# ELU as the sum of an exponential and a rectified line, and the residual as a product with the identity, in the first stage of a graph network

**Profiler page.** How to read it: one execution, slowest core, us unless ns; L and a number is a source line. 1 busy time by engine, 2 the same in 40 slices (tenths; PEclk the granted TensorE clock), 3 DMA queues, 4 the chain that set the end, 5 groups by cost and what they waited for, 6 DMA issues and landing times. The chain is left out here.

```text
span 4547.5 us, 59418 instructions
## 1 busy us (share of the span) xinstructions
PE 3553.4 (78%) x14977; PEld 2216.8 (49%) x14977; DVE 3385.6 (74%) x10483; ACT 2202.8 (48%) x4450; POOL 3131.7 (69%) x2777
## 2 busy tenths in 40 slices
PE   5687777756777566669998999999699678687975
PEld 3465565643444466534444555555344367564321
DVE  7777888765666588846654888888698689797964
ACT  1366666642433377723336777777233322123732
POOL 1378878757777488767764888888567568362557
PEclk9888989888999788879998999999899889898988
DMA  3344444433333367644442444433334278694853
GB/s 91 97 126 115 123 123 123 119 100 84 96 95 97 96 200 206 200 114 139 139 134 92 132 131 132 133 130 121 105 122 129 89 224 250 151 195 144 272 188 113
DMA packets 463646, 621.80 MB, mean 137 GB/s; under 512 B 71541, under 2 KB 220204, under 8 KB 463308
## 3 DMA queue, kind: packets, MB, share of 16 engines
q1 hardware_dynamic: 402700, 534.09, 38.0%
q0 software_dynamic: 54912, 83.37, 8.8%
q10 hardware_dynamic: 5696, 0.55, 0.1%
HBM read 402.95 MB, written 218.46 MB: 137 GB/s over the span
## 5 line engine op out<-in xcount | busy, mean ns | idle before, releaser
L1180 PE MATMUL ps<-big,Whh 128*128 128x512 f32 x1176 | 537.9, 594 | 0.5 <-ACT big L1385 0.5
L697 PE MATMUL ps<-W2b,hid 128*128 128x128 f32 x1568 | 249.5, 326 | 197.7 <-DVE rN L882 197.7
L1600 PE MATMUL ps<-big,We 128*128 128x512 f32 x800 | 357.0, 599 | 8.8 <-DVE big L1750 4.3
L697 PEld LDWEIGHTS ps<-W2b,hid 128*128 128x128 f32 x1568 | 236.7, 236 | 234.9 <-issue 233.1
L1180 PEld LDWEIGHTS ps<-big,Whh 128*128 128x128 f32 x1176 | 213.2, 191 | 214.6 <-issue 211.8
L1213 POOL TENSOR_TENSOR big<-big 128x512 f32<-128x512 f32 x196 | 247.9, 1284 | 71.5 <-ACT big L1207 71.5
L712 ACT ACTIVATE hid<-ps,b 128x512 f32<-128x512 f32 x196 | 134.0, 686 | 299.6 <-PE ps L690 289.4
L594 POOL DMA_INDIRECT me<-node_tab,ix x208 | 217.4, 1045 | 72.3 <-issue 52.5
L1750 DVE SCALAR_TENSOR_TENSOR big<-r2N,zN 128x512 f32<-128x512 f32 x400 | 253.8, 686 | 9.6 <-ACT zN L1661 5.6
L601 POOL DMA_INDIRECT meta<-me,rank_ix x208 | 214.0, 1029 | 63.1 <-issue 60.6
L1198 DVE SCALAR_TENSOR_TENSOR big<-ps,bhh,hid 128x512 f32<-128x512 f32 x196 | 146.4, 747 | 139.6 <-ACT hid L1191 135.8
(11 more groups left out here) (403 smaller groups left out, 10864.8 us busy)
## 6 DMA issues: line engine op xcount, KB each, us to landing
xN<-x_tab SPq DMA_DIRECT2D x196, 256.0 KB, 3.3
h_tab<-yN SPq DMA_DIRECT2D x124, 256.0 KB, 2.4
krow<-key_row SPq DMA_DIRECT2D x100, 256.5 KB, 4.4
agg<-in_xt SPq DMA_DIRECT2D x98, 256.0 KB, 3.3
big<-x_tab SPq DMA_DIRECT2D x98, 256.0 KB, 3.2
x_tab<-hid SPq DMA_DIRECT2D x98, 256.0 KB, 3.5
agg<-x_tab SPq DMA_DIRECT2D x98, 256.0 KB, 2.8
x_tab<-zN SPq DMA_DIRECT2D x98, 256.0 KB, 2.0
```

Source lines behind the costliest of these rows:

```text
L697: last = nc.tensor.matmul(OUT0[:, spans[j]], hid1[g % 2][:, c, spans[j]], W2b[:, c, :], start=(c == 0), stop=(c == 1))
L1180: last = nc.tensor.matmul(bank[:, :], Whh[:, l, c * D:(c + 1) * D], h, start=True, stop=not both)
L1600: last = nc.tensor.matmul(MS[:, :], We[:, l * NTYPE + t, :], masked[g % 2][:, t, :], start=(t == 0), stop=(t == NTYPE - 1))
```

**Old kernel.**

| | us |
|---|---|
| median of 3 runs | 4545.39 (4541.1 to 4553.61) |
| profiled execution, its own time | 4549.65 |
| span of the profiled execution | 4547.5 |
| busy over the span: TensorE | 3553.4 (78%) |
| vector engine | 3385.6 (74%) |
| GpSimd | 3131.7 (69%) |
| ScalarE | 2202.8 (48%) |
| vector engine busy between 60 and 200 us (the histogram) | 124.0 of 140 |
| last `residual1` of this stage starts at | 983.8 |

**Reference program.**

```python
def _L0_gnn_ref(x, edge_index, edge_attr, u, batch, W1a, b1a, W1b, b1b, W2a, b2a, W2b, b2b):
    ...
    agg = summed / jnp.maximum(counts, 1.0)[:, None]      # 0 for a node without edges
    z = jnp.concatenate([x, agg], axis=1)
    return jax.nn.elu(z @ W2a + b2a) @ W2b + b2b          # 128 -> 256 -> 128
...
x = _layernorm(x + _L0_gnn_ref(x, ...), axis=-1)
```

**Change tried.** ELU(v) was computed as max(v, min(exp(v), 1) - 1), with two steps of the vector engine. Now it is relu(v) + min(exp(v), 1), which is ELU(v) + 1: ScalarE writes exp(v) and relu(v), and one step of the vector engine joins them. The surplus 1 is taken out by subtracting the column sums of W2b from the output bias, once, in the set-up. The rows of x are no longer loaded nor given the bias; `out0` adds x by a product of the transposed tile with the identity in the same accumulation, and `residual1` adds the constant bias tile. The hidden activations have three buffers instead of two, the hidden product two banks instead of three, the output two instead of one, the transposed input seven buffers instead of four, and the steps from the second product on come one dense step later.

```diff
@@ -219,6 +219,7 @@
         Wf = sb("Wf", [P, 2, HID])
         b0 = sb("b0", [P, 10])
         b2b_bc = sb("b2b_bc", [P, J, D])
+        b2b_less = sb("b2b_less", [P, J, D])
         WL1 = sb("WL1", [P, D])
         Wp = sb("Wp", [P, D])
         bp = sb("bp", [P, 1])
@@ -257,6 +258,7 @@
         xb = [sb(f"xb{u}", [P, J, D]) for u in range(2)]
         hid2 = [[sb(f"hid{q}{u}", [P, 2, GR]) for u in range(2)] for q in range(2)]
         hid = hid2[0]
+        hid3 = [sb(f"hid_c{u}", [P, 2, GR]) for u in range(2)]
         agg = [sb(f"agg{u}", [P, 2, GR]) for u in range(2)]
         r2N = [sb(f"r2N{u}", [P, J, D]) for u in range(2)]
         norm_bufs = [[[sb(f"{n}_{k}{u}", [P, J, w]) for u in range(2)] for n, w in
@@ -434,12 +436,15 @@
 
                 dve.wait_ge(wf_p, 1)
                 nc.vector.tensor_tensor(b0[:, 6:8], b0[:, 4:6], B[0][:, 0:2], ADD).then_inc(floats, 1)
+                for j in range(J):
+                    last = nc.vector.tensor_tensor(b2b_less[:, j, :], b2b_bc[:, j, :], H[1][0][:, 0:D], SUB)
+                last.then_inc(floats, 1)
                 dve.wait_ge(tpe, 3)
                 nc.vector.tensor_copy(me[:, :, 0:3].rearrange("p t f -> p f t"), ef[:, 0:3, :]).then_inc(floats, 1)
                 nc.vector.tensor_copy(ix[:, IX_SRC, :], ef[:, 0, :]).then_inc(floats, 1)
                 nc.vector.tensor_copy(ix[:, IX_DST, :], ef[:, 1, :]).then_inc(floats, 1)
                 nc.vector.memset(inv_e[:, :], 1.0).then_inc(floats, 1)
-                dve.wait_ge(floats, 6)
+                dve.wait_ge(floats, 7)
 
             @block.tensor
             def _(pe):
@@ -459,6 +464,8 @@
                             for q in range(2):
                                 last = nc.tensor.matmul(B[0][:, c:c + 1], W2a[:, 1 + q, c * P:(c + 1) * P], b0[:, 2 + q:3 + q],
                                                         start=(q == 0), stop=(q == 1))
+                        for c in range(2):
+                            last = nc.tensor.matmul(H[1][0][:, 0:D], ones[:, :], W2b[:, c, :], start=(c == 0), stop=(c == 1))
                         last.then_inc(wf_p, 1)
                     nc.tensor.transpose(PS[f % 2][:, 0:ET], raw_f[0:ET, f, :], ident[0:ET, 0:ET]).then_inc(tp, 1)
 
@@ -466,9 +473,9 @@
 
         ph = Phase()
         (hoth, histd, cum, tot, off, offs, start_, tabs, own_d, has_d, map_d, hot, hotT, looked, counted, based, eqd, radd, base_w, ranked,
-         hidd, expd, tmin, elud, xbd, y1d, r1d, st1d, mvd, epsd, powd, shd, x1d) = ph.sems(33)
+         hidd, reld, elud, xbd, y1d, r1d, st1d, mvd, epsd, powd, shd, x1d) = ph.sems(32)
         tab_st, mv_set, squared, squared_hi, hot_hi = ph.sems(5)
-        rows_in, x_in, xt_in, o1 = ph.sems(2), ph.sems(3), ph.sems(4), ph.sems(3)
+        rows_in, xt_in, o1 = ph.sems(2), ph.sems(7), ph.sems(3)
         noted, stored = gat_a, sca_a
 
 
@@ -496,14 +503,13 @@
         COUNT, LOOK = PS[0:2], PS[2:4]
 
 
-        HB, OUT0 = [PS[4], PS[5], PS[7]], PS[6]
-        xd = [*x2N[0], spare_x]
-        xt = [agg[u][:, h, :] for u in range(2) for h in range(2)]
-        hid1 = hid2[0]
+        HB, OUT0 = PS[4:6], PS[6:8]
+        xt = [*(agg[u][:, h, :] for u in range(2) for h in range(2)), *(flat(t) for t in (*x2N[0], spare_x))]
+        hid1, above = [*hid2[0], hid3[0]], [*hid2[1], hid3[1]]
         r1, x1, st1 = rN, [*yN, x2N[1][0]], norm_bufs[0][0]
         bias = [b0[:, 4 + h:5 + h] for h in range(2)]
         spans = [slice(j * P, (j + 1) * P) for j in range(J)]
-        LAST = NG + 5
+        LAST = NG + 6
 
         def moment(q):
             return mvq[q][:, 0:2 * J].rearrange("p (j m) -> p j m", j=J)
@@ -554,27 +560,18 @@
                         sp.dma_start(hi_bc[k], raw_rows[k, i * GR:(i + 1) * GR].partition_broadcast(P)).then_inc(rows_in[k], 16)
                         sp.dma_start(key_bc[k][:, :], raw_rows[2 + k, i * GR:(i + 1) * GR].partition_broadcast(P)).then_inc(rows_in[k], 16)
 
-                def load_x(g):
-                    after(sp, xbd, g - 3)
-                    if g == NG - 1:
-                        sp.dma_start(flat(xd[g % 3])[0:TAILP, :], tail(a["x"])).then_inc(x_in[g % 3], 16)
-                    else:
-                        sp.dma_start(flat(xd[g % 3]), group(a["x"], g)).then_inc(x_in[g % 3], 16)
-
                 def load_xt(g):
-                    after(sp, hidd, 2 * (g - 4) + 1)
-                    sp.dma_start(xt[g % 4], plane(a["xt"], g)).then_inc(xt_in[g % 4], 16)
+                    after(sp, y1d, g - 7)
+                    sp.dma_start(xt[g % 7], plane(a["xt"], g)).then_inc(xt_in[g % 7], 16)
 
                 def store1(g):
                     after(sp, x1d, g)
                     sp.dma_start(group(x1_tab, g), flat(x1[g % 3])).then_inc(o1[g % 3], 16)
 
                 def dense(k):
-                    staged(k + 1, NG, load_x)
                     staged(k + 2, NG, load_xt)
-                    staged(k - 5, NG, store1)
-
-                load_x(0)
+                    staged(k - 6, NG, store1)
+
                 load_xt(0)
                 load_xt(1)
                 follow(table=table, dense=dense, rank=lambda at: quarters(at, first=((0, rows),)))
@@ -615,11 +612,6 @@
                     if 0 <= i - 2 < EG:
                         place(i - 2, s)
 
-                def add_bias(g):
-                    after_ring(pool, x_in, g, 16)
-                    after(pool, r1d, g - 2)
-                    nc.gpsimd.tensor_tensor(flat(xb[g % 2]), flat(xd[g % 3]), flat(b2b_bc), ADD).then_inc(xbd, 1)
-
                 def power(g):
                     after(pool, epsd, g)
                     after(pool, shd, g - 2)
@@ -627,8 +619,7 @@
                     nc.gpsimd.tensor_tensor(rsq[g % 2][:, 0:J], veq[g % 2][:, 0:J], mhalf[:, 0:J], ALU.pow).then_inc(powd, 1)
 
                 def dense(k):
-                    staged(k - 1, NG, add_bias)
-                    staged(k - 3, NG, power)
+                    staged(k - 4, NG, power)
 
                 follow(table=table, rank=rank, dense=dense)
                 for k in range(2):
@@ -686,19 +677,20 @@
                 def hidden(g):
                     after_ring(pe, xt_in, g, 16)
                     for h in range(2):
-                        after(pe, elud, 2 * g + h - 3)
-                        nc.tensor.matmul(HB[(2 * g + h) % 3][:, :], W2a[:, 0, h * P:(h + 1) * P], xt[g % 4], start=True, stop=True).then_inc(hidd, 1)
+                        after(pe, reld, 2 * g + h - 2)
+                        nc.tensor.matmul(HB[h][:, :], W2a[:, 0, h * P:(h + 1) * P], xt[g % 7], start=True, stop=True).then_inc(hidd, 1)
 
                 def out0(g):
-                    after(pe, elud, 2 * g + 1)
-                    after(pe, r1d, g - 1)
+                    after(pe, elud, g)
+                    after(pe, r1d, g - 2)
                     for j in range(J):
+                        nc.tensor.matmul(OUT0[g % 2][:, spans[j]], xt[g % 7][:, spans[j]], ident[:, :], start=True, stop=False)
                         for c in range(2):
-                            last = nc.tensor.matmul(OUT0[:, spans[j]], hid1[g % 2][:, c, spans[j]], W2b[:, c, :], start=(c == 0), stop=(c == 1))
+                            last = nc.tensor.matmul(OUT0[g % 2][:, spans[j]], hid1[g % 3][:, c, spans[j]], W2b[:, c, :], start=False, stop=(c == 1))
                     last.then_inc(y1d, 1)
 
                 def dense(k):
-                    staged(k - 2, NG, out0)
+                    staged(k - 3, NG, out0)
                     staged(k, NG, hidden)
 
                 follow(hist=hist, table=table, rank=rank, dense=dense)
@@ -706,11 +698,12 @@
             @block.scalar
             def _(act):
                 def exps(g):
-                    after(act, y1d, g - 2)
+                    after(act, y1d, g - 3)
+                    after(act, elud, g - 3)
                     for h in range(2):
                         after(act, hidd, 2 * g + h)
-                        last = nc.scalar.activation(hid1[g % 2][:, h, :], HB[(2 * g + h) % 3][:, :], ACT.Exp, bias=bias[h])
-                    last.then_inc(expd, 1)
+                        nc.scalar.activation(hid1[g % 3][:, h, :], HB[h][:, :], ACT.Exp, bias=bias[h])
+                        nc.scalar.activation(above[g % 3][:, h, :], HB[h][:, :], ACT.Relu, bias=bias[h]).then_inc(reld, 1)
 
                 def scale1(g):
                     q = g % 2
@@ -721,7 +714,7 @@
                     last.then_inc(x1d, 1)
 
                 def dense(k):
-                    staged(k - 4, NG, scale1)
+                    staged(k - 5, NG, scale1)
                     staged(k, NG, exps)
 
                 def hot_row(k):
@@ -877,9 +870,8 @@
 
                 def residual1(g):
                     after(dve, y1d, g)
-                    after(dve, xbd, g)
                     after(dve, x1d, g - 2)
-                    nc.vector.tensor_tensor(flat(r1[g % 2]), OUT0[:, :], flat(xb[g % 2]), ADD).then_inc(r1d, 1)
```

(25 more changed lines are left out.)

**Forecast.** With GpSimd relieved, TensorE was to bound the ranking, at 368 us for a 400 us window. About 60 us from some 104 quarters and 10 us from the histogram, 70 gained, gave 4,475 us, range 4,435 to 4,515.

**After the run.** Run time went down by 2.4%.

The changed kernel takes 4436.21 us, median of 8 runs (4428.78 to 4440.93); the kernel before took 4549.05 us beside it, median of 8. The ratio is 0.9755, with a 95% interval of 0.9744 to 0.9766: 2.4% faster. The profiled execution took 4449.07 us, its span is 4447.2 us.

A forecast was written before the change was run, and what follows sets the result against it.

The forecast's parts named there:

- GpSimd sets the pace of the ranking.: Ranking of edges beside the dense groups: GpSimd, 322 us busy plus 58.6 us of gaps, is taken for 381 of 400 us.
- Two banks and one more step of lag take TensorE's wait away.: In the 400 us ranking window, TensorE's 90.7 us wait for the residual addition, which holds the one output bank, goes away.
- TensorE becomes the limit, 368 us for what took 400.: Ranking window: TensorE rises from 306 to 360 us busy and becomes the limit; the window takes 368 us, 8% less.
- GpSimd falls to 327 us of the window.: Ranking window: removing 42 bias additions of 1.28 us, 54 us, takes GpSimd from 381 to 327 us.
- The vector engine falls to 294 us or less, ScalarE rises to 319.: Ranking window: vector engine falls from 320 us busy to 294 or less; ScalarE, at 261, gains 58 us of rectifications.
- The histogram gives 10 us.: Histogram, vector engine busy 124.0 of 140 us: 0.7 to 0.8 us less for each of about 13 groups.
- The loads of x are worth nothing.: No wait for the load of x shows among the profile rows, so dropping its bytes gains nothing.
- It ends slower if ScalarE and TensorE alternate over the two hidden banks.: Alternating instead of overlapping costs 1.4 us in each of 88 groups, 123 us, ending near 4,598 us; chance of slower 0.04.

**Why the prediction was right in the time and partly wrong in the cause.**

**The main cause.** The ranking of the edges, beside which the first block runs, became 92 us shorter, from 815 to 723 us, because two limits of nearly the same length were lifted together: GpSimd's own work, and the one output bank, which tied TensorE to the vector engine's residual addition within the same step. Taking the bias addition off GpSimd is worth little alone and much with the rest. With that addition alone gone, the kernel before took 4524.6 us, a gain of 16 us. The rest of the change alone gave 16 us too: with an unused addition of the same size put back on GpSimd, the changed kernel took 4528.1 us. Together they gave 113 us, 4436.2 us. The second bank is worth 62 to 79 us once the addition is gone. In the kernel before without the addition, two output banks, with the old ELU and lags kept and at the price of one hidden bank, made it 4462.6 us instead of 4524.6. One bank put back in the changed kernel made it 4507.0 us.

What the bank is worth while GpSimd keeps the addition is not shown. The second figure of 16 us is that of the rest of the change as a whole, and this brings a cost of its own: the joining step of the new ELU holds up gathers, which took 256 us in that run's ranking against 217 us before. By that difference, up to 39 us more might come from the bank alone; this is an estimate, and no run shows it.

Each ratio is to the kernel before as it was run beside that kernel (4541 to 4549 us):

| GpSimd's addition | output banks, rest of the kernel | us | ratio |
|---|---|---|---|
| there | one, old | 4549.1 | 1 |
| gone | one, old | 4524.6 | 0.9961 |
| gone | one, as changed otherwise | 4507.0 | 0.9925 |
| there (unused) | two, as changed | 4528.1 | 0.9962 |
| gone | two, old ELU and lags | 4462.6 | 0.9819 |
| gone | two, as changed | 4436.2 | 0.9755 |

The steps of the prediction, one by one:

- **"GpSimd sets the pace of the ranking."** Half right. Over the ranking before, GpSimd was busy 634.5 us and 113.1 us in the gaps in front of its transfers, 748 of 815 us. But it was not the only limit, and this is the step that the prediction left out. When its addition was taken away alone, its busy time fell by 111 us, the ranking only from 815 to 800 us, and GpSimd waited 159 us for the vector engine instead of 38. A share of 92% for the busiest engine did not exclude a second limit at 98% (800 of 815 us).
- **"Two banks and one more step of lag take TensorE's wait away."** Right in direction, and it counted for more than I gave it: the prediction treated it as what lets TensorE's sum of work be reached. With one bank put back in the changed kernel, 71 to 79 of the 113 us were lost, 4507.0 us. TensorE's wait for the residual addition was 185 us over the ranking before and 45 us after. The second bank carries this more than the lag: with one bank and the longer lag the gain was 34 us, with two banks and the old lag (and the old ELU), GpSimd's addition gone in both, it was 81 us. No run changed the lag alone.
- **"TensorE becomes the limit, 368 us for what took 400."** Wrong. Without the product with the identity, TensorE was busy 53 us less in the ranking and the kernel took 4434.0 us against 4436.2 us, the same. TensorE's added work was oversized: I added half of one line's 108 us, 54 us in the window of 400 us, to the engine's busy time, which is about 110 us over the ranking. The added products cost 53 us there, half of that, because the busy times of TensorE's lines overlap (summed line by line they are 772 us, where the engine was busy 635). The rest of its work took 28 us less (582 us without the identity products, against 610 before), while the granted clock rose from 0.88 to 0.91; with the identity products it was 0.95. So TensorE's busy time rose by 25 us in all, from 610 to 635. It did not hold the window at 368 us: 54 quarters took 360 us there, 6.67 us each, and the whole ranking gave 92 us where 60 were forecast.
- **"GpSimd falls to 327 us of the window."** Wrong, and the reason was not foreseen. For the same 54 quarters (a quarter is a fourth of a group of edges) it came to 354 us: 331.5 us busy and 61.6 us of gaps were measured for 60 quarters. The gathers grew from 1.05 to 1.35 us on average in the window, since many started beside the joining step of the new ELU; over the ranking 61 of the 208 took 2.0 us and the others 1.02 us. This is a cost of the change, and the run that replaced the joining step by statistics instructions of no less duration priced it: 4385.6 us, 43 to 51 us less. So GpSimd remained the limit, at 690 of 723 us, busy or in its gaps: 110 us put back on it made the ranking 83 us longer, and 59 us of gathers taken off it made it 52 us shorter.
- **"The vector engine falls to 294 us or less, ScalarE rises to 319."** Right, with room: for the same 54 quarters they came to 275 and 305 us (305.6 and 338.6 us for 60).
- **"The histogram gives 10 us."** Right: the stretch up to the first gather went from 145.6 us to 135.0. There the vector engine was busy 141.6 of the 145.6 us before and 127.6 of 135.0 us after.
- **"The loads of x are worth nothing."** No run kept these loads as the only difference, so it stays open. The kernel before with only GpSimd's addition taken away kept them, and so did the one with two output banks and the old ELU, at 4462.6 us; neither shows anything against it.
- **"It ends slower if ScalarE and TensorE alternate over the two hidden banks."** It did not happen. ScalarE's waits for the hidden product fell from 232 us to 32 us, though its busy time rose from 519 to 603 us.

The time, 4436.2 us, lay 1.2 us inside the lower bound of 4435 to 4515, and the gain of 113 us was half as much again as the 70 to 74 us forecast. That it fell into the range was partly luck. Two errors pulled against each other: TensorE's work was put too high, and the held gathers were left out. Without the held gathers the time was 4385.6 us, far below the range.

Not settled: how the 26 to 32 us between the old ELU with two output banks (4462.6 us) and the changed kernel divide between the new ELU, its third hidden buffer, the identity product and the later lag. The profiled execution of the changed kernel, 4449.1 us, was itself 13 us above the median, so the profiles show 100 of the 113 us.

**What to carry to other kernels.**

When the engine that is busiest, counting the gaps in front of its own transfers, has little to wait for, look for a second chain of nearly the same length before giving the whole relief as gain: here the relief of GpSimd alone gave 0.4%, the rest of the change alone 0.4%, and both together 2.4%. A buffer that lets a producer run one step ahead is worth trying together with the relief of the limiting engine, not after it. Don't add a line's busy time in full to TensorE's total, since its lines overlap (here the added products cost 53 us and not 110). And when work moves to longer vector instructions, look at which of GpSimd's instructions will start beside them: the wait that orders the two engines can put them in step, so that they collide again and again, here in 61 of 208 gathers.

**What the runs showed of the hardware.**

**Gathers beside a vector instruction that reads two SBUF tiles.** A gather that GpSimd starts while the vector engine joins two tiles of 128x1024 in SBUF is held until the join ends. In the timeline of the changed kernel (start us, duration us, engine, line):

```profile
512.22 1.04 POOL L619 TENSOR_TENSOR rsq<-veq,mhalf 128x4 f32<-128x4 f32 x1
...
513.29 0.16 DVE L869 SCALAR_TENSOR_TENSOR shq<-mvq,rsq 128x4 f32<-128x4 f32 x1 [5.15 <-POOL rsq L619]
513.38 1.22 DVE L897 SCALAR_TENSOR_TENSOR hid_c<-hid_c 128x1024 f32<-128x1024 f32 x1
513.46 2.03 POOL L591 DMA_INDIRECT me<-node_tab,ix  x1 [0.20 <-issue]
```

**The granted clock.** It differed between the kernels, and not with the amount of TensorE's work. Over the ranking it was 0.88 before, when TensorE was busy 610 of 815 us, and 0.95 after, at 635 of 723 us; without the identity product it was 0.91, at 582 of 723 us. For nearly the same busy time it was 0.87 with GpSimd's addition alone taken away, 611 of 800 us, and 0.97 with the join replaced, 617 of 671 us.
